# First graph attention: mask passes over eight source tiles, and the additions of the partial sums moved to VectorE

## The edit

Mask passes go over eight tiles at a time and not four, so there are four per sign and unit. VectorE makes two steps of eight itself (three in every sixteenth group). The positive mask is written over the step that it is made from, so a step's buffer is free only when TensorE has multiplied it. The eviction comes in two halves, and the additions are done by VectorE, between the passes of the next unit but one; so is the work for the own rows in the last eight units. GpSimd only starts the loads of the adjacency strips. The buffer that the program keeps for dynamic DMA descriptors is set to 8192 bytes.

```diff
-    QUADS = NT // 4
+    OCT = 8
+    OCTS = NT // OCT
     RING = 4
-    EXTRA = 10
+    EXTRA = 16
-        step = s.sb("step", [P, RING, 4, CW], F8E5)
-        pos = s.sb("pos", [P, RING, 4, CW], F8)
-        neg = s.sb("neg", [P, RING, 4, CW], F8)
+        step = s.sb("step", [P, RING, OCT, CW], F8E5)
+        neg = s.sb("neg", [P, RING, OCT, CW], F8)
...
+        pos = step[:].bitcast(F8)
...
         def on_vector(n):
-            return range(2 if n % EXTRA == 0 else 3, 4)
+            return range(OCT - 3 if n % EXTRA == 0 else OCT - 2, OCT)
...
                 if n >= RING:
-                    act.wait_ge(pos_made, n - RING + 1)
-                for t in range(4):
+                    act.wait_ge(multiplied, n - RING + 1)
+                for t in range(OCT):
...
+                nc.vector.tensor_tensor(words(pos[:, n % RING]), words(pos[:, n % RING]),
+                                        words(k.strips[c % 2][:, OCT * j:OCT * (j + 1), :]), ALU.bitwise_and).then_inc(pos_made, 1)
...
+            def evacuate(u, half):
+
                 c, h, b = u // H, u % H, u % 2
-                dve.wait_ge(multiplied, QUADS * (u + 1))
-                if u > 0:
-                    dve.wait_ge(parted, u)
...
+                tiles = slice(half * TC // 2, (half + 1) * TC // 2)
+                dve.wait_ge(multiplied, OCTS * (u + 1))
+                nc.vector.tensor_tensor(scaled[:, tiles], acc[:, b, tiles, 0:2 * VG].rearrange("p q (z v) -> p q z v", z=2),
+                                        k.row_factors[:, c * TC + half * TC // 2:c * TC + (half + 1) * TC // 2, h, :].unsqueeze(3).to_broadcast(
+                                            [P, TC // 2, 2, VG]),
                                         ALU.mult).then_inc(evac, 1)
+
+            def join_low(u):
+
+                dve.wait_ge(evac, 2 * (u + 1))
+                nc.vector.tensor_tensor(scaled[:, :, :, 0:F + 1], scaled[:, :, :, 0:F + 1], scaled[:, :, :, F + 1:VG], ALU.add).then_inc(parted, 1)
+
+            def join_signs(u):
+                c, h, b = u // H, u % H, u % 2
+                dve.wait_ge(parted, u + 1)
+                if u >= 2:
+                    dve.wait_ge(num_out[b], 16 * (u // 2))
+                nc.vector.tensor_tensor(num[:, b], scaled[:, :, 0, 0:F], scaled[:, :, 1, 0:F], ALU.add).then_inc(num_ready, 1)
+                nc.vector.tensor_tensor(k.den[:, c * TC:(c + 1) * TC, h:h + 1], scaled[:, :, 0, F:F + 1], scaled[:, :, 1, F:F + 1],
+                                        ALU.add).then_inc(den_made, 1)
...
+            def own_work(h, j):
+
+                if h == 0 and j == 0:
+                    own_divisors()
+                if h == 2:
+                    own_divide(j)
+                if h in (3, 4):
+                    own_mean(2 * (h - 3) + j // 2, j % 2)
+                if h == 5:
+                    own_add(j)
+
             own_step(0)
-            for n in range(U * QUADS):
-                u, j = n // QUADS, n % QUADS
+            for n in range(U * OCTS):
+                u, j = n // OCTS, n % OCTS
                 positive(n)
-                if n + 1 < U * QUADS:
+                if n + 1 < U * OCTS:
                     own_step(n + 1)
                 negative(n)
-                if j == 3 and u > 0:
-                    evacuate(u - 1)
-                if n == (U - H) * QUADS:
-                    own_divisors()
+                if j < 2 and u > 1:
+                    (join_low, join_signs)[j](u - 2)
+                if j >= 2 and u > 0:
+                    evacuate(u - 1, j - 2)
+                if u >= U - H:
+                    own_work(u - (U - H), j)
+            join_low(U - 2)
+            join_signs(U - 2)
             own_moments()
-            evacuate(U - 1)
+            for half in range(2):
+                evacuate(U - 1, half)
+            join_low(U - 1)
+            join_signs(U - 1)
             own_norm()
...
-    nc = _bacc.Bacc("TRN2", target_bir_lowering=False, num_devices=CORES)
+    nc = _bacc.Bacc("TRN2", target_bir_lowering=False, num_devices=CORES, dynamic_dma_scratch_size=8192)
```

More of the change, by code:

```diff
@@ L490, in gat @@
         arow = k.arow
-        step = s.sb("step", [P, RING, 4, CW], F8E5)
-        pos = s.sb("pos", [P, RING, 4, CW], F8)
-        neg = s.sb("neg", [P, RING, 4, CW], F8)
+        step = s.sb("step", [P, RING, OCT, CW], F8E5)
+        neg = s.sb("neg", [P, RING, OCT, CW], F8)
         scaled = s.sb("scaled", [P, TC, 2, VG], F32)
-        part = s.sb("part", [P, TC, 2, F + 1], F32)
         num = s.sb("num", [P, 2, TC, F], F32)
@@ L513, in gat @@
         num_out = k.num_out
-        own_in, own_w_in, own_factors, own_steps, own_summed = (
-            s.sem(n) for n in ("own_in", "own_w_in", "own_factors", "own_steps", "own_summed"))
+        own_in, own_w_in, own_summed = (s.sem(n) for n in ("own_in", "own_w_in", "own_summed"))
         chain, own_var, own_rooted = s.sem("chain"), s.sem("own_var"), s.sem("own_rooted")
@@ L529, in load_own @@
             def load_own():
-                sp.wait_ge(neg_made, QUADS * H * (C - 1))
+                sp.wait_ge(neg_made, OCTS * H * (C - 1))
                 for b in range(2):
@@ L554, in _ @@
                 if u + 2 < U:
-                    sp.wait_ge(act_stepped, QUADS * (u + 1))
-                    sp.wait_ge(own_stepped, QUADS * (u + 1))
+                    sp.wait_ge(act_stepped, OCTS * (u + 1))
+                    sp.wait_ge(own_stepped, OCTS * (u + 1))
                     load_rows(u + 2)
@@ L574, in _ @@
                 if n >= RING:
-                    act.wait_ge(pos_made, n - RING + 1)
-                for t in range(4):
+                    act.wait_ge(multiplied, n - RING + 1)
+                for t in range(OCT):
                     if t not in on_vector(n):
                         ins = nc.scalar.activation(step[:, n % RING, t, :], arow[:, b, :], ACT.Sigmoid, scale=STEEP,
-                                                   bias=k.steep[:, h, 4 * j + t:4 * j + t + 1], saturate=False)
+                                                   bias=k.steep[:, h, OCT * j + t:OCT * j + t + 1], saturate=False)
                 ins.then_inc(act_stepped, 1)
@@ L594, in own_step @@
                 if n >= RING:
-                    dve.wait_ge(pos_made, n - RING + 1)
+                    dve.wait_ge(multiplied, n - RING + 1)
                 for t in on_vector(n):
-                    ins = nc.vector.tensor_scalar(step[:, n % RING, t, :], arow[:, b, :], k.a_j[:, 4 * j + t, h:h + 1], 0.0,
+                    ins = nc.vector.tensor_scalar(step[:, n % RING, t, :], arow[:, b, :], k.a_j[:, OCT * j + t, h:h + 1], 0.0,
                                                   ALU.add, ALU.is_gt, saturate=False)
@@ L601, in positive @@
             def positive(n):
-                u, j = n // QUADS, n % QUADS
+                u, j = n // OCTS, n % OCTS
                 c = u // H
                 if u % H == 0 and c > 0:
-                    dve.wait_ge(strip_in[c % 2][j // 4], 64 * ((c - 1) // 2 + 1))
+                    dve.wait_ge(strip_in[c % 2][j // 2], 64 * ((c - 1) // 2 + 1))
                 dve.wait_ge(act_stepped, n + 1)
                 dve.wait_ge(own_stepped, n + 1)
+                nc.vector.tensor_tensor(words(pos[:, n % RING]), words(pos[:, n % RING]),
+                                        words(k.strips[c % 2][:, OCT * j:OCT * (j + 1), :]), ALU.bitwise_and).then_inc(pos_made, 1)
@@ L608, in positive, with negative @@
+            def negative(n):
+                u, j = n // OCTS, n % OCTS
+                c = u // H
+                dve.wait_ge(pos_made, n + 1)
                 if n >= RING:
                     dve.wait_ge(multiplied, n - RING + 1)
[L610 to L618, removed]
@@ L620, in evacuate @@
-            def evacuate(u):
-                c, h, b = u // H, u % H, u % 2
-                dve.wait_ge(multiplied, QUADS * (u + 1))
-                if u > 0:
-                    dve.wait_ge(parted, u)
-                nc.vector.tensor_tensor(scaled[:], acc[:, b, :, 0:2 * VG].rearrange("p q (z v) -> p q z v", z=2),
-                                        k.row_factors[:, c * TC:(c + 1) * TC, h, :].unsqueeze(3).to_broadcast([P, TC, 2, VG]),
-                                        ALU.mult).then_inc(evac, 1)
+                nc.vector.tensor_tensor(words(neg[:, n % RING]), words(pos[:, n % RING]),
+                                        words(k.strips[c % 2][:, OCT * j:OCT * (j + 1), :]), ALU.bitwise_xor).then_inc(neg_made, 1)
@@ L636, in own_divisors, with own_divide, own_mean, own_add @@
                 link(nc.vector.reciprocal(own_rden[:], own_rden[:]))
-                nc.vector.tensor_scalar(own_rden[:], own_rden[:], k.top_wh[:, 0:1], None, ALU.mult).then_inc(own_factors, 1)
+                link(nc.vector.tensor_scalar(own_rden[:], own_rden[:], k.top_wh[:, 0:1], None, ALU.mult))
+            def own_divide(t):
+                dve.wait_ge(own_in, 32)
```

(32 more changed lines are left out.)

## What the kernel has to compute

```python
wh = (x @ weight).reshape(n, NHEADS, OUT_FEATURES)          # 4096 x 8 x 64
awh_i = (wh * linear_i).sum(axis=2)
awh_j = (wh * linear_j).sum(axis=2)
e = leaky_relu(awh_i[:, None, :] + awh_j[None, :, :], negative_slope=0.2)
e = e + ((1.0 - adj) * NEG_INF)[:, :, None]
a = softmax(e, axis=1)
out = einsum('ijh,jhf->ihf', a, wh)
x = _layernorm(x + out)
```

## The kernel as it stood

| what | value |
|---|---|
| time, three runs (median; lowest to highest) | 1768.46 us; 1767.5 to 1807.56 |
| the profiled execution's span, slowest core | 1759.3 us (cores 1742.5 to 1759.3) |
| busy over the span | TensorE 1586.5, VectorE 1574.4, ScalarE 1327.7, GpSimd 439.3 us |
| TensorE's granted clock, mean of the core | 0.970 of full |
| products of the first attention, positive and negative | 2 x 8192, 218 and 221 ns each |
| steps, ScalarE and VectorE | 1484 (709 ns) and 564 (589 ns) |
| negative mask passes | 512, 745 and 732 ns |
| positive mask passes | 512, 686 and 678 ns |
| start of GpSimd's first sum of unit 0, 58, 62 | 197.75, 1101.96, 1179.01 us |

### Its profile

One profiled execution on the slowest core, in us unless ns is written; L12 is line 12 of the kernel. 1 busy time (PEld: TensorE's weight loads), 2 busy tenths in 40 slices (PEclk: granted clock), 3 DMA queues, 4 the chain that ended last, 5 costly groups with the idle time before them and its releaser, 6 DMA issues. The chain is left out here.

```text
span 1759.3 us, 48863 instructions; the slowest of 8 cores (1742.5 to 1759.3 us)
## 1 busy us (share of the span) xinstructions
PE 1586.5 (90%) x20802; PEld 1258.1 (72%) x20802; DVE 1574.4 (89%) x2588; ACT 1327.7 (75%) x1992; POOL 439.3 (25%) x428
## 2 busy tenths in 40 slices
PE   5996999999999999999999999887899967999996
PEld 2342999999999999999999999883344423555554
DVE  3899999999999999999999999996777876889864
ACT  1355999999999998998999999762223217999995
POOL 3643211313212113112113111433343320010010
PEclk9998999999999999999999999997999977999999
DMA  7340711811813614516317213017999955443300
GB/s 239 33 31 1 65 29 29 77 29 23 75 29 41 66 29 44 54 29 59 48 29 63 34 29 77 20 41 148 210 176 193 209 136 142 96 101 77 69 2 25
DMA packets 140538, 127.69 MB, mean 73 GB/s; under 512 B 53080, under 2 KB 114144, under 8 KB 137888
## 3 DMA queue, kind: packets, MB, share of 16 engines
q1 hardware_dynamic: 96912, 101.48, 24.3%
q0 software_dynamic: 42240, 23.07, 17.7%
q10 hardware_dynamic: 1168, 0.02, 0.0%
HBM read 156.84 MB, written 28.52 MB: 105 GB/s over the span
## 5 line engine op out<-in xcount | busy, mean ns | idle before, releaser
L687 PE MATMUL g_acc<-l_vals,g_pos 128*128 128x130 f16 x8192 | 958.2, 218 | 67.1 <-DVE g_neg L617 65.9
L578 ACT ACTIVATE g_step<-l_arow,l_steep 128x512 fp8e5<-128x512 f32 x1484 | 924.8, 709 | 82.0 <-DVE g_pos L610 70.2
L687 PE MATMUL g_acc<-l_vals,g_neg 128*128 128x130 f16 x8192 | 957.5, 221 | 0.0
L687 PEld LDWEIGHTS g_acc<-l_vals,g_pos 128*128 128x128 fp8e4 x8192 | 802.9, 98 | 82.1 <-DVE g_neg L617 80.2
L687 PEld LDWEIGHTS g_acc<-l_vals,g_neg 128*128 128x128 fp8e4 x8192 | 784.0, 96 | 0.0
L597 DVE TENSOR_SCALAR g_step<-l_arow,l_a_j 128x512 fp8e5<-128x512 f32 x564 | 328.1, 589 | 0.3 <-PEq L133 0.3
L705 POOL TENSOR_TENSOR g_part<-g_scaled 128x520 f32<-128x520 f32 x64 | 95.1, 1486 | 768.4 <-DVE g_scaled L625 751.2
L617 DVE TENSOR_TENSOR g_neg<-g_pos,l_strip 128x512 uint32<-128x512 uint32 x256 | 190.8, 745 | 0.0
L617 DVE TENSOR_TENSOR g_neg<-g_pos,k_shared 128x512 uint32<-128x512 uint32 x256 | 187.4, 732 | 0.0
L610 DVE TENSOR_TENSOR g_pos<-g_step,l_strip 128x512 uint32<-128x512 uint32 x256 | 175.5, 686 | 0.0
L610 DVE TENSOR_TENSOR g_pos<-g_step,k_shared 128x512 uint32<-128x512 uint32 x256 | 173.7, 678 | 1.7 <-ACT g_step L578 1.4
(11 more groups left out here) (234 smaller groups left out, 1724.8 us busy)
## 6 DMA issues: line engine op xcount, KB each, us to landing
l_arow<-scr_a_i SPq DMA_DIRECT2D x64, 256.0 KB, 3.8
scr_v<-p_vv SPq DMA_DIRECT2D x8, 1032.0 KB, 11.0
m_v<-scr_v SPq DMA_DIRECT2D x8, 1032.0 KB, 10.7
k_shared<-adjT POOLq DMA_DIRECT2D x32, 256.0 KB, 17.6
l_strip<-adjT POOLq DMA_DIRECT2D x32, 256.0 KB, 23.9
scr_y<-g_num SPq DMA_DIRECT2D x64, 128.0 KB, 3.7
p_nums<-scr_y SPq DMA_DIRECT2D x7, 1024.0 KB, 14.4
p_xs<-x SPq DMA_DIRECT2D x7, 1024.0 KB, 18.4
```

Source lines behind the costliest of these rows:

```text
L578: ins = nc.scalar.activation(step[:, n % RING, t, :], arow[:, b, :], ACT.Sigmoid, scale=STEEP, bias=k.steep[:, h, 4 * j + t:4 * j + t + 1] ...
L687: mm = pe.matmul(acc[:, b, it, lo:hi], edges[:, n % RING, t, rows], k.vals[:, 4 * j + t, h, lo:hi], start=j == 0 and t == 0 and lo == 0, s ...
```

## A guess before measuring

ScalarE and TensorE together were to bound it at 14.9 us a unit: 41 us saved, plus 7 on the last units, less 4 for filling, gives 44 off 1768. Predicted 1725 us, 8 in 10 between 1712 and 1744.

## Measured

Run time went down by 3.0%.

The changed kernel takes 1717.51 us (median of 4 runs, 1709.98 to 1768.14) against 1767.98 us before (4 runs, 1764.91 to 1807.56): a ratio of 0.9704, 95% interval 0.9678 to 0.9731, so about 52 us less. The forecast was 1725 us, 8 in 10 between 1712 and 1744. Ratios here compare runs in which both halves of the chip had the same clock, and the times of the experiments are of such runs, so a ratio can differ from that of the two medians above.

What follows compares the result with a forecast made beforehand.

Steps and rivals of the forecast that it cites:

- GpSimd's additions stretched VectorE's instructions: First attention: beside GpSimd's sums VectorE's own steps and mask passes last longer, 1.3 us a unit, which the change removes.
- moving them still pays although VectorE then does them: GpSimd's additions on VectorE cost 0.61 + 0.34 + 0.07 us a unit, against 1.3 us of stretched instructions taken away.
- passes over 1024 words cost 1.13 us and not 2 x 0.60: VectorE's mask passes: 0.07 us fixed beside 0.53 streaming per 512 words, so one pass over 1024 takes 1.13 us.
- the bound would move off VectorE: First attention: ScalarE (14.7 us) and TensorE (at most 14.96) set the pace together, taken as 14.9 us a unit.
- VectorE's own new unit: VectorE's work for one head of one chunk after the change: passes, own steps, extras, evictions and additions, 14.55 us.
- The last units: Last four full units: 77 us falls to about 70 as VectorE, not GpSimd, prepares the own rows; 7 us saved.
- Filling: First attention's pipeline: longer pieces cost about 4 us of filling and draining.
- The way to slower: ScalarE refills a slot only after TensorE is done; if that couples three engines, units take 15.9 us, about 1785 total.

## Afterwards

### Why the forecast was right, and where it was short

**The cause.** VectorE set the pace of the first attention, with 15.59 us for each of its 64 units; the change takes 0.92 us a unit off VectorE (to 14.67), and the units then go at 14.76 us, the pace of TensorE, which has no idle time from 300 to 800 us and needs 14.74. That is 0.84 us x 60 = 50 us of the 53.7 us that the stage lost; the program went from 1768 to 1717.5 us. Two parts do it, the end of the collisions with GpSimd and the longer mask passes, and neither alone gives all of it:

| kernel | ratio to before | unit, us |
|---|---|---|
| before | 1 | 15.594 |
| additions on VectorE, passes over four tiles | 0.9805 (0.9775 to 0.9835) | 15.156 |
| passes over eight tiles, additions on GpSimd | 0.9779 (0.9744 to 0.9814) | 14.887 |
| the change | 0.9704 (0.9678 to 0.9731) | 14.756 |
| the change, GpSimd adding as well | 1.0118 (1.0081 to 1.0155) | 15.890 |
| before, additions left out | 0.9669 (0.9632 to 0.9706) | 14.748 |
| the change, additions left out | 0.9694 (0.9659 to 0.9729) | 14.772 |

The second and third rows also have the masks in place, the own rows on VectorE and slightly fewer own steps of VectorE (528 and not 564, 0.2 us a unit), as the change has, so these 0.2 us stand in both. None of the three, nor the smaller buffer for DMA descriptors, was run by itself; the kernel before without the additions has none of them and reaches the same unit, so the gain does not need them.

**That GpSimd's additions stretched VectorE's instructions: right.** The forecast summed VectorE's unit before to 14.27 us without GpSimd and read 1.3 us a unit out of one own step of 1.34 us and one mask pass of 1.12 beside a GpSimd sum. With the additions left out of the kernel before, the same two took 0.48 and 0.69 us; with GpSimd making them too in the changed kernel, for nothing, an ordinary unit went from 14.49 to 15.73 us and the program to 1785.6 us. The Trainium skill, SBUF — State Buffer, section "Who interferes with whom", says that VectorE in a mode that uses both port pairs shares one pair with GpSimd, and that whoever issues first holds it for the whole instruction; and that VectorE with two inputs from SBUF contends with a GpSimd instruction that reads SBUF. The trace agrees: before, GpSimd's sum ran from 618.11 to 619.61 us, and the own step that began at 618.55 ended only behind it, at 619.89.

**That moving them still pays although VectorE then does them: right, and small.** On VectorE they take 1.02 us a unit (0.61 + 0.34 + 0.07 from start to start, where no wait follows), and 0.07 more goes for an eviction in two halves, so the net of the move is 0.2 us. That is small beside the 0.8 us that the kernel before gained when the additions were left out altogether. 0.56 fewer own steps a unit at 0.40 us give another 0.2. Together that is 0.43, and the kernel with short passes measured 15.594 - 15.156 = 0.44.

**That passes over 1024 words cost 1.13 us and not 2 x 0.60: right.** They do (607.42 to 608.55 us after), and VectorE's ordinary unit is 14.49 us with long passes and 15.03 with short ones. The forecast's split of a short pass into 0.53 us of streaming and 0.07 of fixed cost was an estimate, which the measured 1.13 us bears out (0.07 + 2 x 0.53). The Trainium skill, VectorE: DVE Perf Modes, section "The TRN2 errata — SBUF-src ops pay a fixed extra latency per instruction", gives 58 cycles beside one for each element, at 0.96 GHz; that makes 0.59 and 1.13 us, an estimate from the page, and the trace agrees with 0.60 and 1.13.

**That the bound would move off VectorE: right; the pace there was mis-sized.** The forecast summed VectorE's new unit to 14.55 us and took 14.9 us for the whole, near a bound of 14.96 from TensorE's busy time before. That time comes to 58.4 ns a product and includes the end of the last product before each pause. Without pauses 8684 products took 500.00 us, which is 57.6 ns, so 256 take 14.74 us. Three kernels with very different VectorE work stand at it: the kernel before without the additions at 14.748, the change at 14.756, the change without the additions at 14.772. This step's miss is 0.14 us x 60 = 8 us, nearly all that the forecast of 44 us lacked; two smaller ones, 1.6 us too much for the last units and the 2 us of untraced rest below, cancel by luck. ScalarE stands close by, 496.32 us busy of 500, and in the changed kernel without additions VectorE waited for ScalarE for 28.8 us of 500.

**VectorE's own new unit, forecast at 14.55 us: 0.12 short, by one term too small and one left out.** It did not count, because TensorE set the pace. Without waits a unit takes 14.49 us. The extra own step of every fourth unit adds 0.10 on the mean, where the forecast's sum had 0.03. About 0.08 more comes once in eight units from two pairs of own steps of 1.39 and 1.00 us and not 0.87. So VectorE stands at 14.67, only 0.07 to 0.09 us under the pace of the units: the change ends in a near tie. The two parts measured alone, 0.44 and 0.71, add up to 1.15, but the 0.2 us of fewer own steps is in both; without it they give 0.93, which is VectorE's saving of 0.92. Of this the units show 0.84, and 0.08 is hidden behind TensorE.

**The last units: right within 2 us.** The four slowest took 77.05 us before (GpSimd's starts at 1101.96 and 1179.01) and 71.66 after (VectorE's at 1035.34 and 1107.00), for which the forecast had about 70. It laid this to the own rows leaving GpSimd, which was not tried alone. The kernel before without the additions, with the own rows still on GpSimd, took 72.60 us for the four, so most of the 5.4 us can be had without moving them.

**Filling: right.** The forecast put 4 us on the longer pieces. The first product started 3.10 us after the first own step before (176.40 - 173.30) and 7.07 after (180.71 - 173.64), so 4.0 us are lost. The rest of the sum, 53.7 - (50.3 + 5.4 - 4.0) = 2 us, lies in the other units at either end and was not traced further.

**The way to slower, that sharing a buffer between step and mask ties three engines together: did not happen.** ScalarE waited for TensorE to free a buffer 3.7 us in 500 in the changed kernel. Separate buffers of this size were not tried.

### What to carry to other kernels

Read the pace of an engine from start to start, find the instructions of one line that last longer than their likes, and look at what GpSimd does at that moment: here 2.9 to 3.1 us of GpSimd work a unit cost VectorE 1.25 to 1.3, more than VectorE needed to do that work itself (1.02). When several savings lie on one engine, find the next engine's pace without its pauses first, for it caps their sum; here TensorE stood 0.84 us below, and each of the three kernels that brought VectorE under it had the same unit. When two parts measured alone add up to more than both together, look first for what is in both of them.

### What the runs showed of the hardware beyond that

- The collision goes both ways. GpSimd's sum of 128x520 took 1.50 us in an ordinary unit before and 2.03 us with the long passes (in the changed kernel with the additions on GpSimd), and 1.12 us in the last unit, where no mask pass was beside it:

```profile
1179.01 1.50 POOL L705 TENSOR_TENSOR g_part<-g_scaled 128x520 f32<-128x520 f32 x1 [11.72 <-DVE g_scaled L625]
...
1191.67 1.12 POOL L705 TENSOR_TENSOR g_part<-g_scaled 128x520 f32<-128x520 f32 x1 [9.77 <-DVE g_scaled L625]
```

- VectorE's loss in a unit was nearly the same in each pattern: 0.87 + 0.44 us on an own step and a short pass, 1.25 us on a pair of own steps with long passes.
- GpSimd still starts eight strip loads once in eight units, and in the changed kernel VectorE's own steps beside them last longer too: two pairs took 1.39 and 1.00 us and not 0.87, at each of six such places between 290 and 890 us. With passes over four tiles the same loads (5.93 us from 295.62) lengthened no step, and no run left the loads out, so the cause is read from the times alone.

```profile
294.58 6.05 POOL L749 DMA_DIRECT2D k_shared<-adjT  x8 [114.56 <-DVE g_neg L616]
...
295.66 1.39 DVE L596 TENSOR_SCALAR g_step<-l_arow,l_a_j 128x512 fp8e5<-128x512 f32 x2
...
299.85 1.00 DVE L596 TENSOR_SCALAR g_step<-l_arow,l_a_j 128x512 fp8e5<-128x512 f32 x2
```

- One run of the changed kernel with GpSimd adding as well had a granted clock of 0.81 from 225 to 450 us on its slowest core, with TensorE busy throughout, and a mean of 0.88 to 0.90 on all eight cores. The granted clock of four others of the same kernel was 1.00 from 300 to 800 us where it was read, with means of 0.965 to 0.973.
